# A two-layer graph kernel: layer 1's attention product in bfloat16 halves, leaky ReLU scores in one one-source step, and an end taken chunk by chunk

## The chip, the cores and the metric

The kernel runs on one core of one Trainium2 chip. The metric is the time of one execution on the device in microseconds (us), the median over several runs. Engines are named as in the profile: PE (TensorE matmuls), PEld (TensorE weight loads), DVE (VectorE), ACT (ScalarE), POOL (GpSimd), SP (the sync engine, which here only issues DMAs).

## What is computed

The input is `x` (2708 x 128), an adjacency matrix `adj` (2708 x 2708, zeros and ones, about 0.6% ones) and the small weights of two layers. Layer 0 normalizes, attends over neighbours and applies a layer norm. Layer 1, cut to what matters here:

```python
XW = X @ W                                  # 2708 x 128
s_col, s_row = XW @ a[0, :f], XW @ a[0, f:]
Z1  = leaky_relu(s_row[:, None] + s_col[None, :], 0.01)
den = exp(Z1)                               # 2708 x 2708
num = A @ den
att = where(num != 0, den / num, 0)
H   = A @ (att @ XW)
out = layernorm(x + H)
```

So layer 1 has three large products: `A @ den`, `att @ XW` and `A @ (...)`.

## The kernel before

The nodes are split in T = 22 tiles of 128 rows and NC = 6 chunks of 452 columns. `UNITS` is every pair (jt, c) of a tile and a chunk, 132 units, ordered by tile. Nodes are sorted by their scores first (ranks by counting, then gathers by index), which leaves `den` exactly separable for all but a window of a few tiles (`lo` to `hi`) around the kink of the leaky ReLU. So `num` of a unit is one product with precomputed block sums (`EX`, `tab`, line 1471) plus, in a loop on the engine over the window's tiles, products of `A` with the true `den` of these tiles (line 1478).

The main loop of layer 1 goes over v = 0 to 65, two units per v, three v per tile. Each engine has its own instruction stream and they meet at semaphores.

- PE, for v: `num(v)`: where v begins a tile, three registers are loaded from `win`; then for each of two PSUM banks the line 1471 product (it waits until ACT has read that bank for v-1, `s_ln`), then the loop over the window's tiles, four products each (two banks, den's two bfloat16 parts), then two tiny closing products (line 1482) whose end tells ACT that both banks are ready. After `num(v)` come the products `XWs[jt].T @ att` of the two units of v-2 (`LAG` = 2, line 1492), in float32, which add up over jt in PSUM banks 0 to 5.
- ACT, for v: the logarithm of both banks (line 589), at a tile's first v the exponential of the next window's scores (line 568), then the exponentials of the two units (line 595), which are the attention `exp(z - ln num)`.
- DVE, for v: for each unit u, the scores of unit u+2 (line 1122, one operation of two full inputs: `max(rb + .99 c, .01 rb)`, with .01 c added as ACT's bias), then the subtraction of the logarithm (line 1136). At a tile's first v it makes the next window's scores (lines 1052, 1056), at its second v the two halves of the window's `den` (lines 1067, 1069).
- The scores, attention and logarithms live in ring slots `tZ` (NZ = 7) and `tL` (NL = 3).
- POOL gathers `A`'s rows in order (line 411), waits for the block sums, and then gathers `XW`'s rows in order, 22 indirect DMAs of one tile each into `XWs`, which is the memory X (line 417). Then it waits for the end of the loop.

After the loop (before): all six chunks of `Y = (att @ XW).T` are copied from PSUM, half by DVE (line 1147), half by ACT (line 603); PE transposes them in six groups through two banks (line 1505), DVE and ACT copy the groups to `Y3` (lines 1156, 608), SP writes them to DRAM in two DMAs (lines 302, 305). DVE takes the minimum and maximum of Y (lines 1158, 1159) and `scale_of` makes a scale. POOL gathers Y's rows back in the original order (line 427) in four groups, DVE splits them in two half-precision parts (lines 759, 761), PE does the last large product (lines 1516, 1298), and DVE and POOL the layer norm.

Of the kernel before, what the change touches and what calls it, by code (L numbers as in the profile page):

```python
# [5 lines left out]
P = 128  # L6
N = 2708
T = 22
# [19 lines left out]
DENB = 3 * ((T + WN - 1) // WN)  # L28
# [55 lines left out]
def adj_resnorm2_kernel(nc, x, adjT, alpha, beta, W, a, rowk, out):  # L84
    with ExitStack() as ctx:
# [3 lines left out]
        def sem(name):  # L89
# [66 lines left out]
        den_b = R1[:, DEN0:DEN0 + NDEN * P].bitcast(BF16).rearrange("p (t c j) -> p t c j", t=NDEN, c=2)  # L156
# [3 lines left out]
        rb01 = R1[:, RB1:RB1 + N]  # L160
        emptied = R1[:, RB1:RB1 + T * D // 2].bitcast(BF16)
        tab = R1[:, RB1 + N:RB1 + N + N // 2].bitcast(BF16)
        fw = R1[:, RB1 + N + N // 2:RB1 + N + N // 2 + WN * P]
        fw3 = fw.rearrange("p (t j) -> p t j", t=WN)
        rest = RB1 + N + N // 2 + WN * P
# [3 lines left out]
        slots = [ring[:, 5, :], R1[:, rest:rest + RW]] + [AO[:, q * RW:(q + 1) * RW] for q in range(3)]  # L169
# [11 lines left out]
        onec, colsum = sm[:, 15:16], is0  # L181
        pm, top = sm[:, 16:17], sm[0:1, 17:18]
# [5 lines left out]
        c99, c01, isempty = rs, rrs, dis  # L188
# [45 lines left out]
        s_num, s_ln, s_z1, s_sub, s_att1, s_y = (sem(n) for n in ("s_num", "s_ln", "s_z1", "s_sub", "s_att1", "s_y"))  # L234
        s_empty, s_emptymm, s_rbm, s_rb01, s_c99, s_winset = (
            sem(n) for n in ("s_empty", "s_emptymm", "s_rbm", "s_rb01", "s_c99", "s_winset"))
        s_ypad, s_YTa, s_YTd, s_orow, s_YTT, s_Y3d, s_Y3a, s_yp = (
            sem(n) for n in ("s_ypad", "s_YTa", "s_YTd", "s_orow", "s_YTT", "s_Y3d", "s_Y3a", "s_yp"))
# [44 lines left out]
        def _(eng):  # L283
# [15 lines left out]
            q(x1d.rearrange("(t p) d -> p t d", p=P), AO3).then_inc(s_x1d, 16)  # L299
            sp.wait_ge(s_Y3d, 2)  # L300
            sp.wait_ge(s_Y3a, 1)
            q(Yv[:, 0:12, :], Y3[:, 0:12, :]).then_inc(s_Yd, 16)
            sp.wait_ge(s_Y3d, 3)
            sp.wait_ge(s_Y3a, 3)
# [12 lines left out]
        def _(eng):  # L317
# [119 lines left out]
        def _(eng):  # L437
# [117 lines left out]
            av.wait_ge(s_zt, 2)  # L555
# [3 lines left out]
            def den_exp(jt, wide):  # L559
# [5 lines left out]
                with eng.If(reg["wide"] == wide):  # L565
                    av.wait_ge(s_denz, 2 * (jt + 1))
                    part = den_f if wide else fw
                    S.activation(part, part, ACT.Exp).then_inc(s_dene, 1)
# [6 lines left out]
            for c, (c0, w) in enumerate(CH):  # L575
                av.wait_ge(s_blocks, 6 * (T - 1) + c + 1)
                av.wait_ge(s_rb01, 1)
                S.activation(tab[:, c0:c0 + w], PSALL[:, c, 0:w], ACT.Copy).then_inc(s_tabh, 1)
            for v in range(NV):
# [19 lines left out]
            av.wait_ge(s_y, NU)  # L599
            av.wait_ge(s_sub, NU)  # L600
            for c in range(1, NC, 2):
                c0, w = CH[c]
                S.activation(YT[:, c0:c0 + w], PSALL[:, c, 0:w], ACT.Copy).then_inc(s_YTa, 1)
            for g in range(1, len(GRP), 2):
                t0, nb = GRP[g]
                av.wait_ge(s_YTT, g + 1)
                av.wait_ge(s_YTd, 3)
                S.activation(Y3[:, t0:t0 + nb, :], PSALL[:, g % 2, 0:nb * P].rearrange("p (b d) -> p b d", b=nb),
# [4 lines left out]
        def _(eng):  # L613
# [941 lines left out]
```

## Time and profile before

| what | value |
|---|---|
| median of 3 runs | 824.22 us (824.03 to 824.93) |
| the profiled execution | 822.91 us, span of the trace 821.1 us |
| mean granted TensorE clock, share of full | 0.936 |
| busy, share of the span | PE 85%, DVE 79%, ACT 55%, PEld 47%, POOL 35% |
| main loop of layer 1, from the first line 1471 product to the last of line 1492 | 459.2 to 727.6 us |

The profile is of one execution. Busy shares are averages over stages of different kinds. Matmuls are pipelined and their ends are modelled, so that a row's length can be more than the distance to the next row of its engine: where it matters, distances between starts are used. "Issue" as the cause of idle time is time in which the engine waited for nothing that the profile shows.

### The profile page before, as it was taken

What the parts mean: (1) busy time and instruction counts of PE and PEld (TensorE: products, weight loads), DVE (VectorE), ACT (ScalarE), POOL (GpSimd) and SP (SyncE); (2) the same over time, 40 slices, a digit from 0 to 9 for tenths busy, and PEclk for the clock granted to TensorE, in tenths of its full rate; (3) what the DMA queues carried; (4) which work ended last, traced back from release to release, by engine and by line L of the source; (5) the groups of instructions that cost most, each with busy time, mean ns of one, the idle gap of its engine ahead of it and who ended that gap; (6) DMA issues with size and microseconds to landing.
All of it is one profiled execution on the core that took longest, in us unless ns stands there. A gap on an engine that the chain in (4) does not pass through costs nothing.

```text
span 821.1 us, 13449 instructions
## 1 busy us (share of the span) xinstructions
PE 700.3 (85%) x4380; PEld 383.9 (47%) x4380; DVE 649.5 (79%) x1428; ACT 448.6 (55%) x705; POOL 285.2 (35%) x294
## 2 busy tenths in 40 slices
PE   5599999999979888843799899999999999955895
PEld 5243334333438777732445344444444444433684
DVE  3599999999987799998866778776777777862584
ACT  2398888888851156785202466665666666740000
POOL 6378888777760211112820460000000000007431
PEclk9999999999977999955799999999999999996998
DMA  9953454980000000021970010000000000023110
GB/s 210 209 96 68 76 93 73 408 334 1 1 4 1 14 21 14 15 84 58 382 305 1 26 46 1 1 1 0 1 2 1 0 2 1 0 71 121 31 39 20
DMA packets 24552, 58.22 MB, mean 71 GB/s; under 512 B 2634, under 2 KB 13918, under 8 KB 24478
## 3 DMA queue, kind: packets, MB, share of 16 engines
q0 software_dynamic: 7744, 33.39, 16.0%
q1 hardware_dynamic: 16734, 23.92, 8.1%
q8 instruction: 37, 0.61, 0.3%
q14 instruction: 37, 0.30, 0.1%
HBM read 51.59 MB, written 20.96 MB: 88 GB/s over the span
## 4 chain that ended last, share of the span: by engine, by line
PE 53%; DVE 29%; issue 10%; POOL 3%; ACT 2%; DMA 2%; DVEq 0%; POOLq 0%; SPq 0%; ACTq 0%
PE PSALL L1492 14%; PE PSALL L1478 13%; PE PSALL L1298 7%; DVE ring L724 7%; DVE R L733 6%; PE PSALL L1411 5%; PE PSALL L1471 3%; DVE R L845 2%; POOL X L427 2%; PE PSALL L1278 2%; PE PSALL L1226 2%; DVE XN L845 1%; PE PSALL L1354 1%; PE PSALL L1516 1%; PE PSALL L1482 1%
## 5 line engine op out<-in xcount | busy, mean ns | idle before, releaser
L369 POOL TENSOR_TENSOR R<-R,ring 128x452 f32<-128x452 f32 (+1 forms) x126 | 151.6, 1204 | 33.2 <-ACT ring L462 31.5
L733 DVE SCALAR_TENSOR_TENSOR R<-ring,R 128x452 bf16<-128x452 f32 (+1 forms) x132 | 134.5, 1020 | 0.0
L1478 PE MATMUL PSALL<-AT,R 128*128 x516 | 117.4, 355 | 4.1 <-issue 1.4
L1278 PE MATMUL PSALL<-R,AO 128*128 128x452 bf16 (+2 forms) x396 | 99.5, 361 | 16.0 <-DVE R L733 15.0
L462 ACT ACTIVATE ring<-ring,sm 128x452 f32<-128x452 f32 (+1 forms) x132 | 88.5, 670 | 27.9 <-DVE ring L724 21.1
L1226 PE MATMUL PSALL<-XN 128*128 128x452 f16 (+2 forms) x396 | 99.2, 362 | 4.6 <-issue 4.2
L1298 PE MATMUL PSALL<-R,AT 128*128 128x256 f16 (+1 forms) x836 | 99.5, 280 | 0.0
L470 ACT ACTIVATE R<-ring,sm 128x452 bf16<-128x452 f32 (+1 forms) x132 | 88.6, 671 | 4.3
L1298 PEld LDWEIGHTS PSALL<-R,AT 128*128 128x128 bf16 (+1 forms) x836 | 82.6, 100 | 11.7 <-issue 0.2
L1492 PE MATMUL PSALL<-ring,X 128*128 128x452 f32 (+1 forms) x188 | 84.8, 567 | 0.0
L423 POOL MEMSET R<- 128x108 f32 x1 | 0.2, 188 | 237.4 <-PE PSALL L1492 237.4
L724 DVE TENSOR_TENSOR ring<-PSALL,AT 128x452 f32<-128x452 f32 (+1 forms) x132 | 81.0, 613 | 1.0 <-PE PSALL L1226 1.0
L1478 PEld LDWEIGHTS PSALL<-AT,R 128*128 x516 | 49.3, 96 | 65.1 <-issue 41.1
L595 ACT ACTIVATE ring<-ring,st 128x452 f32<-128x452 f32 x94 | 62.9, 670 | 25.4 <-DVE ring L1136 25.4
L1122 DVE SCALAR_TENSOR_TENSOR ring<-R,st 128x452 f32<-128x452 f32 x94 | 64.1, 682 | 0.0
L1278 PEld LDWEIGHTS PSALL<-R,AO 128*128 128x128 bf16 (+1 forms) x396 | 28.8, 98 | 73.2 <-DVE R L733 58.4
L1226 PEld LDWEIGHTS PSALL<-XN 128*128 128x128 f16 (+1 forms) x396 | 33.0, 97 | 51.1 <-DVE ring L724 27.8
L1411 PE MATMUL PSALL<-AT,X 128*128 128x452 bf16 (+1 forms) x264 | 52.9, 361 | 2.2 <-DVE X L984 2.2
L391 POOL TENSOR_TENSOR ln<-ln,sm 128x1 f32<-128x1 f32 (+1 forms) x22 | 13.7, 621 | 96.3 <-DVE ln L801 96.3
L529 ACT ACTIVATE XN<-R 128x128 bf16<-128x128 bf16 (+20 forms) x28 | 37.9, 1354 | 15.3 <-DVE R L845 13.8
L589 ACT ACTIVATE ring<-PSALL,sm 128x452 f32<-128x452 f32 x44 | 27.8, 632 | 26.9 <-PE PSALL L1482 26.9
L1492 PEld LDWEIGHTS PSALL<-ring,X 128*128 128x128 f32 x188 | 32.0, 189 | 19.5 <-issue 18.1
(247 smaller groups left out, 1099.7 us busy)
## 6 DMA issues: line engine op xcount, KB each, us to landing
AT<-in_adjT POOLq DMA_DIRECT2D x22, 677.0 KB, 7.5
ATd<-AT SPq DMA_DIRECT2D x2, 7447.0 KB, 31.0
XWd<-ring SPq DMA_DIRECT2D x11, 128.0 KB, 1.8
x1d<-AO SPq DMA_DIRECT2D x1, 1408.0 KB, 5.8
out<-ring SPq DMA_DIRECT2D x21, 64.0 KB, 1.5
Yd<-R SPq DMA_DIRECT2D x1, 768.0 KB, 3.7
Yd<-R SPq DMA_DIRECT2D x1, 640.0 KB, 4.1
AT<-ATd,idx POOLq DMA_INDIRECT x22, 9.7
```

Of the source, the lines that this page charges most:

```text
L369: i = G.tensor_tensor(ES_, ES_, z, ALU.add)
L462: S.activation(z, z, ACT.Exp, scale=bcol[0:rows, :]).then_inc(s_exp, 1)
L470: S.activation(fh, z, ACT.Identity, bias=mone[0:rows, :]).then_inc(s_exp, 1)
L724: V.tensor_tensor(z, PSALL[0:rows, b, 0:w], A_, ALU.mult).then_inc(s_z, 1)
L733: V.scalar_tensor_tensor(F[0:rows, RW:RW + w], z, 1.0, F[0:rows, 0:w], ALU.subtract, ALU.subtract).then_inc(s_low, 1)
L1122: V.scalar_tensor_tensor(z_of(u), rb[:, c0:c0 + w], c99[:, jt:jt + 1], rb01[:, c0:c0 + w], ALU.add, ALU.max).then_inc(s_z1, 1)
L1226: m = TE.matmul(PSALL[0:rows, b, 0:w], lh[:, jt * P:jt * P + rows], rh[:, c0:c0 + w], start=(k == 0), stop=(k == 2))
L1278: m = TE.matmul(PSALL[:, c, 0:w], half_[0:rows, jt, :], F[0:rows, o:o + w], start=(jt == 0 and k == 0), stop=(jt == T - 1 and k == 2))
L1298: ins = TE.matmul(PSALL[0:m, bank, 0:2 * D], AT[:, jt, it * P:it * P + m], parts[:, jt, :, :].rearrange("p c d -> p (c d)"), start=(jt == ...
L1411: m = TE.matmul(PSALL[:, c, 0:w], W3[q][:, t * P:(t + 1) * P], AT[:, t, c0:c0 + w], start=(t == 0 and q == 0), stop=(t == T - 1 and q == 1))
L1478: TE.matmul(PSALL[:, b, 0:w], d, AT[:, bass.ds(k, 1), c0:c0 + w].rearrange("p o j -> p (o j)"), start=False, stop=False)
L1492: TE.matmul(PSALL[:, c, 0:CH[c][1]], XWs[:, jt, :], z_of(u), start=(jt == 0), stop=(jt == T - 1)).then_inc(s_y, 1)
```

## The change

1. The product of line 1492 is done with two bfloat16 parts of each operand, three products per unit (high x high, high x low, low x high) in place of one float32 product. The high part of the attention is the upper half of each float32 word, read where it lies with a step of two elements; the low part is made by DVE (`attention_low`, one operation with two full inputs per unit) and written into the lower half of the same words. DVE does it for unit u-2 just before the scores of unit u+2.
2. XW is split likewise, by POOL: three operations per tile (128 x 128), written into the two halves of X's words. This stands in POOL's stream after the 22 gathers, and PE's product of tile jt waits for it (`s_xws`).
3. The scores become `max(rb' + .99 c, 0)` with `rb' = .99 rb`, one operation with one full input; what is left out, exp(.01 r), is a factor of the whole row and is multiplied onto Y at the end (`erb`, an exponential on ACT before the loop); exp(.01 c) falls out against `num`. The window's `den` is made by three operations of one input each (128 x 128), and its high half is again read in place, so that one operation is left in place of the two of lines 1067 and 1069.
4. The ring of scores grows from 7 slots to 8.
5. The end: DVE takes each chunk of Y out of PSUM with the factor, then its minimum and maximum, one chunk after the other, after the last `attention_low`; PE transposes into six banks as the chunks come; ACT copies groups 0 to 3, DVE groups 4 and 5 after the reductions. SP's first DMA waits for three of ACT's copies, the second for all.

The core of the diff:

```diff
+        XWh = X[:, :].bitcast(BF16).rearrange("p (t d c) -> p t d c", t=T, c=2)
-        NZ, NL = 7, 3
+        NZ, NL = 8, 3
 (POOL, after the gathers of XW)
+            for t in range(T):
+                gp.wait_ge(s_AT[t], 48)
+                if t:
+                    gp.wait_ge(s_xws, 3 * t)
+                G.tensor_copy(iota[:, :], XWs[:, t, :]).then_inc(s_xws, 1)
+                gp.wait_ge(s_xws, 3 * t + 1)
+                G.tensor_tensor(XWh[:, t, :, 0], XWs[:, t, :], iota[:, :], ALU.subtract).then_inc(s_xws, 1)
+                gp.wait_ge(s_xws, 3 * t + 2)
+                G.tensor_copy(XWh[:, t, :, 1], iota[:, :]).then_inc(s_xws, 1)
 (ACT)
-                    av.wait_ge(s_c99, 2)
-                    S.activation(z_of(u), z_of(u), ACT.Exp, bias=c01[:, jt:jt + 1]).then_inc(s_att1, 1)
+                    S.activation(z_of(u), z_of(u), ACT.Exp).then_inc(s_att1, 1)
 (DVE, window)
-                    V.tensor_tensor(fw3, cb3[:, jt, :]..., rsrt[:, bass.ds(where["base"], WN)]..., ALU.add)
-                    V.scalar_tensor_tensor(fw, fw, SLOPE, fw, ALU.mult, ALU.max).then_inc(s_denz, 1)
+                    for q in range(WN):
+                        V.tensor_scalar(den_w[:, s + q, :], cb3[:, jt, :], rsrt[:, q:T][:, bass.ds(where["base"], 1)],
+                                        r01[:, q:T][:, bass.ds(where["base"], 1)], ALU.add, ALU.max).then_inc(s_denz, 1)
...
 (DVE, units)
-                V.scalar_tensor_tensor(z_of(u), rb[:, c0:c0 + w], c99[:, jt:jt + 1], rb01[:, c0:c0 + w],
-                                       ALU.add, ALU.max).then_inc(s_z1, 1)
+                V.tensor_scalar(z_of(u), rb[:, c0:c0 + w], c99[:, jt:jt + 1], 0.0, ALU.add, ALU.max).then_inc(s_z1, 1)
+            def attention_low(u):
+                high, lower = halves_of(u)
+                dv.wait_ge(s_att1, u + 1)
+                V.tensor_tensor(lower, z_of(u), high, ALU.subtract).then_inc(s_alo, 1)
...
                 for u in (2 * v, 2 * v + 1):
+                    if u >= 2:
+                        attention_low(u - 2)
                     if u + 2 < NU:
                         attention_scores(u + 2)
 (DVE, end)
+            for u in range(NU - 2, NU):
+                attention_low(u)
+            for c, (c0, w) in enumerate(CH):
+                dv.wait_ge(s_y, NU - NC + c + 1)
+                V.tensor_tensor(YT[:, c0:c0 + w], PSALL[:, c, 0:w], erb[:, c0:c0 + w], ALU.mult).then_inc(s_YTd, 1)
+                dv.wait_ge(s_YTd, c + 1)
+                own.step(V.tensor_reduce(ends[:, c:c + 1], YT[:, c0:c0 + w], AX.X, ALU.min))
+                own.step(V.tensor_reduce(ends[:, NC + c:NC + c + 1], YT[:, c0:c0 + w], AX.X, ALU.max))
 (PE)
-                        TE.matmul(PSALL[:, c, 0:CH[c][1]], XWs[:, jt, :], z_of(u), ...)
+                        pe.wait_ge(s_alo, u + 1)
+                        pe.wait_ge(s_xws, 3 * (jt + 1))
+                        for k, (part, att) in enumerate(((1, high), (1, lower), (0, high))):
+                            m = TE.matmul(PSALL[:, c, 0:CH[c][1]], XWh[:, jt, :, part], att,
+                                          start=(jt == 0 and k == 0), stop=(jt == T - 1 and k == 2))
```

Before the loop the change also drops one DVE pass over 2708 columns (line 1001) and one over 2816 (line 1024), and scales `rb` in the pass that was there (line 999).

## Rows read from the trace of the kernel before

**Rows 1.** Timeline, v = 0: start us, length us, engine, line; no line 1492 yet.

```profile
462.07 0.11 PEld L1482 LDWEIGHTS PSALL<-ones,U 1*128 1x128 bf16 x2 [0.37 <-issue]
462.82 0.63 ACT L589 ACTIVATE R<-PSALL,sm 128x452 f32<-128x452 f32 x1
...
464.15 0.50 PEld L1478 LDWEIGHTS PSALL<-AT,R 128*128 x4 [0.49 <-issue]
...
466.00 0.11 PEld L1482 LDWEIGHTS PSALL<-ones,U 1*128 1x128 bf16 x2 [0.38 <-issue]
```

**Rows 2.** Timeline, v = 4, inside a tile, with the line 1492 product.

```profile
478.99 0.11 PEld L1482 LDWEIGHTS PSALL<-ones,U 1*128 1x128 bf16 x2 [0.38 <-issue]
479.12 1.78 PE L1492 MATMUL PSALL<-ring,X 128*128 128x452 f32 x4
479.74 0.63 ACT L589 ACTIVATE ring<-PSALL,sm 128x452 f32<-128x452 f32 x1
480.73 0.55 PE L1471 MATMUL PSALL<-R,AO 128*128 128x452 bf16 x2
480.95 0.64 PEld L1478 LDWEIGHTS PSALL<-AT,R 128*128 x4
481.12 1.77 PE L1478 MATMUL PSALL<-AT,R 128*128 x8
482.81 0.11 PEld L1482 LDWEIGHTS PSALL<-ones,U 1*128 1x128 bf16 x2 [0.37 <-issue]
```

**Rows 3.** Timeline, the end of the next v, which begins a tile.

```profile
487.30 0.11 PEld L1482 LDWEIGHTS PSALL<-ones,U 1*128 1x128 bf16 x2 [0.37 <-issue]
```

**Rows 4.** Timeline, v = 61, one window tile: ACT alone, then PEld alone.

```profile
711.09 0.63 ACT L589 ACTIVATE ring<-PSALL,sm 128x452 f32<-128x452 f32 x1
712.30 0.49 PEld L1478 LDWEIGHTS PSALL<-AT,R 128*128 x4 [0.44 <-issue]
```

**Rows 5.** Timeline, first and last gather of XW, and PE's first line 1492 product.

```profile
460.30 0.95 POOL L417 DMA_INDIRECT X<-XWd,idx  x1 [43.60 <-PE PSALL L1411]
...
470.95 1.78 PE L1492 MATMUL PSALL<-AO,X 128*128 128x452 f32 x4
...
489.01 1.21 POOL L417 DMA_INDIRECT X<-XWd,idx  x1 [0.30 <-issue]
```

**Rows 6.** Timeline of the last stage: the same 36 products after a pause and again.

```profile
748.82 6.75 PE L1516 MATMUL PSALL<-R,AT 128*128 128x256 f16 x36 [7.34 <-DVE R L761]
756.69 4.10 PE L1516 MATMUL PSALL<-R,AT 128*128 128x256 f16 x36 [1.12 <-DVE R L761]
```

**Rows 7.** Windows: PE, PEld, DVE, ACT, POOL busy (x), granted clock, DMA share, GB/s.

```profile
750.00:752.00 2.00, 2.00 (x12) 1.38 (x10) 0.00 (x0) 0.00 (x0) 1.69 (x2) 0.50 0.98 367
```

**Rows 8.** Groups by line and shape, DVE: busy us, mean ns.

```profile
L1122 DVE SCALAR_TENSOR_TENSOR ring<-R,st 128x452 f32<-128x452 f32 x78 | 53.2, 683 | 0.0
L1136 DVE TENSOR_TENSOR ring<-ring 128x452 f32<-128x452 f32 x31 | 19.4, 626 | 6.2 <-ACT ring L589 5.9
L1158 DVE TENSOR_REDUCE sm<-R 128x1 f32<-128x2816 f32 x1 | 3.1, 3075 | 0.0
L1022 DVE TENSOR_SCALAR R<-XN,sm 128x2816 f32<-128x2816 f32 x1 | 1.7, 1680 | 0.0
```

**Rows 9.** Groups by line: layer 0's DVE step beside POOL, 100 to 200 us; POOL's cast.

```profile
L733 DVE SCALAR_TENSOR_TENSOR R<-ring,R 128x452 bf16<-128x452 f32 x56 | 55.8, 996 | 0.0
...
L346 POOL CAST iota<-ring 128x128 bf16<-128x128 int32 x1 | 0.3, 290 | 0.1
```

**Rows 10.** Timeline of the end of the loop and what follows it.

```profile
719.60 0.11 PEld L1482 LDWEIGHTS PSALL<-ones,U 1*128 1x128 bf16 x2 [0.38 <-issue]
...
722.63 0.11 PEld L1482 LDWEIGHTS PSALL<-ones,U 1*128 1x128 bf16 x2 [0.37 <-issue]
...
733.78 0.36 SPq L305 DMA_DIRECT2D Yd<-R  x1
...
738.18 0.95 POOL L427 DMA_INDIRECT X<-Yd,idx  x1 [10.36 <-DMA Yd<-R]
```

More of the change, by code:

```diff
@@ L159, in adj_resnorm2_kernel @@
         RB1 = DEN0 + NDEN * P
[L160 removed]
+        erb = R1[:, RB1:RB1 + N]
         emptied = R1[:, RB1:RB1 + T * D // 2].bitcast(BF16)
         tab = R1[:, RB1 + N:RB1 + N + N // 2].bitcast(BF16)
[L163 to L165 removed]
+        rest = RB1 + N + N // 2
         EX = AO[:, 1408:2816].bitcast(BF16)
@@ L168, in adj_resnorm2_kernel @@
         cb3 = cb.rearrange("p (t j) -> p t j", t=T)
-        slots = [ring[:, 5, :], R1[:, rest:rest + RW]] + [AO[:, q * RW:(q + 1) * RW] for q in range(3)]
+        slots = [ring[:, 5, :], R1[:, rest:rest + RW], R1[:, rest + RW:rest + 2 * RW]] + [AO[:, q * RW:(q + 1) * RW] for q in range(3)]
         slots += [ring[:, q, :] for q in range(5)]
-        NZ, NL = 7, 3
+        NZ, NL = 8, 3
         tL, tZ = slots[0:NL], slots[NL:]
+        XWh = X[:, :].bitcast(BF16).rearrange("p (t d c) -> p t d c", t=T, c=2)
         YT = R1[:, 0:NP]
@@ L552, in _ @@
             row_sum(1, T - 1)
-            av.wait_ge(s_zt, 2)
+            av.wait_ge(s_rbm, 6)
+            S.activation(erb, rb[:, 0:N], ACT.Exp, scale=SLOPE / (1.0 - SLOPE)).then_inc(s_erb, 1)
+            av.wait_ge(s_zt, 1)
             S.activation(zt, zt, ACT.Exp).then_inc(s_eexp, 1)
@@ L565, in den_exp @@
                 with eng.If(reg["wide"] == wide):
-                    av.wait_ge(s_denz, 2 * (jt + 1))
-                    part = den_f if wide else fw
+                    av.wait_ge(s_denz, 3 * (jt + 1))
+                    s = T + jt % 2 * WN
+                    part = den_w[:, 0:T, :] if wide else den_w[:, s:s + WN, :]
                     S.activation(part, part, ACT.Exp).then_inc(s_dene, 1)
@@ L1158, in _ @@
-            own.step(V.tensor_reduce(up_y, YT, AX.X, ALU.min))
-            k = own.step(V.tensor_reduce(down_y, YT, AX.X, ALU.max))
-            dv.wait_ge(s_dve2, k)
-            V.scalar_tensor_tensor(pm, up_y, -1.0, down_y, ALU.mult, ALU.max).then_inc(s_pm, 1)
-            scale_of(1, (PSALL[0:1, 2, 0:P], PSALL[:, 2, 0:1]), 1.0, up_y, down_y)
+            for u in range(NU - 2, NU):
+                attention_low(u)
+            ends = ln[:, :, :].rearrange("p s q -> p (s q)")
+            dv.wait_ge(s_z1, NU)
@@ new lines, in _ @@
+            dv.wait_ge(s_erb, 1)
+            for c, (c0, w) in enumerate(CH):
[4 more added lines that the diff above has]
+                own.step(V.tensor_reduce(ends[:, NC + c:NC + c + 1], YT[:, c0:c0 + w], AX.X, ALU.max))
+            ends_ok = own.n
@@ new lines, in _ @@
+            V.memset(orow, 1.0).then_inc(s_orow, 1)
+            dv.wait_ge(s_dve2, ends_ok)
+            k = own.step(V.scalar_tensor_tensor(ends[:, 0:NC], ends[:, 0:NC], -1.0, ends[:, NC:2 * NC], ALU.mult, ALU.max))
+            dv.wait_ge(s_dve2, k)
+            V.tensor_reduce(pm, ends[:, 0:NC], AX.X, ALU.max).then_inc(s_pm, 1)
+            for g, (t0, nb) in enumerate(GRP[4:6]):
+                dv.wait_ge(s_YTT, g + 5)
+                V.tensor_copy(Y3[:, t0:t0 + nb, :], PSALL[:, g + 4, 0:nb * P].rearrange("p (b d) -> p b d", b=nb)
+                              ).then_inc(s_Y3d, 1)
@@ L1474, in num @@
                         at = nc.s_assert_within(k + reg["off"], 0, NDEN - 1, skip_runtime_bounds_check_because="a window tile, or one of all")
-                        for part in range(2):
-                            d = den_b[:, bass.ds(at, 1), part, :].rearrange("p o j -> p (o j)")
+                        for part in (1, 0):
+                            d = den_h[:, bass.ds(at, 1), :, part].rearrange("p o j -> p (o j)")
                             for b, c0, w in pair:
```

150 lines of the change are left out of this document (58 added, 92 removed).

## The prediction

> **What bounds the kernel now.** I read first the busy shares. PE leads with 85%, and the loop over v is a third of the span, so by the page alone PE's products would be the bound and a shorter product at line 1492 would be time won. The chain of waits says the same: it steps from line 1478 to line 1492 and back. The timeline of single v says otherwise, and the forecast rests on it.
>
> Take the start of the closing weight loads of line 1482 as the clock of a v. Inside a tile, a v takes 482.81 - 478.99 = 3.82 us [rows 2]. ACT reads the two banks; its second logarithm ends at 479.74 + 0.63 = 480.37, that is 1.38 after the start. PE's first weight load of line 1478 is at 480.95, 0.58 later. From there to the next line 1482 it is 1.86, for two window tiles of some 0.98 and 0.88 each: the four weight loads of a tile take 0.50 (0.125 per pair of load and product), and the rest is the engine's loop, since four products of about 0.2 fill less. So one v is 1.38 + 0.58 + 1.86 = 3.82, without the product of line 1492 in the sum. Line 1492 runs from 479.12 to 480.73, in the time in which PE waits for ACT anyway; it ends only just in time.
>
> Two groups tell that this is no accident. In v = 61 ACT is late: the logarithm ends at 711.72, and line 1478 begins at 712.30, again 0.58 later [rows 4]; products do not set it, ACT's end does. And in v = 0 there is no product of line 1492 at all. The logarithm ends at 463.45, 1.38 after the start, line 1478 comes 0.70 later, and the v takes 466.00 - 462.07 = 3.93 [rows 1]: not faster with the product taken away altogether, but 0.11 slower. A v that begins a tile takes 487.30 - 482.81 = 4.49 [rows 2, 3], since three register loads stand ahead of its products on PE's stream. The loop is thus a ring of PE's closing products, ACT's logarithms and PE's own instruction stream, and the change shortens none of these three.
>
> **The change, part by part.** The sum is made against the profiled execution, 822.91 us with a span of 821.1; the median of the runs is 1.3 above it.
>
> *The product itself.* Four half products (float32, two passes each unit) with a start-to-start time of 1.61 per v become six of about 0.2 (eight take 1.77 with a gap of the loop in them, [rows 2]), so 1.2. It ends at about 1.3 after the start in place of 1.75, and ACT's second logarithm ends at 1.38: PE waits 0.1 longer for ACT. Worth nothing by the ring above. The nearest row for a PE that waits there is v = 0, with 3.93 in place of 3.82 [rows 1]. I take half of this, 0.06, for the 42 two-tile v inside a tile: **+2.5** (0 to +5). At a tile's start the register loads stand behind two more pairs, 2 x 0.125 = 0.25; how much of it shows is not in the trace, so half for 20 of them: **+2.5** (0 to +5).
>
> *XW's split on POOL.* This is the largest term. POOL's stream is in order, and the splits stand behind all 22 gathers. These start at 460.30 because the block sums use X until then, and go out one per 1.25 us at best (0.95 and a pause of 0.30); the last starts at 489.01 and takes 1.21 [rows 5]. Before, PE's first product at 470.95 needed only the first gathers. Now it needs the split of tile 0: end of the gathers between 460.3 + 22 x 1.25 = 487.8 and 490.2, say 489.0 (DVE is idle in the stall and disturbs POOL less); then three POOL operations of 128 columns, of at least 0.29, the length of a cast of that size [rows 9], and with the waits between them some 1.7 together. So 490.7 in place of 470.95: **+19.7** (17.7 to 21.7). Behind that product on PE is all of `num(3)`; DVE and ACT can only finish the units of v up to 2. Nothing of it comes back later, since the ring has no slack that a full queue could use up. The later tiles' splits (1.7 us each against 12 us per tile) are in time.
>
> *The clock.* PE then has stood for 20 us. After 7.3 us without work, 36 products took 6.75 us at a granted clock of 0.50, the 1.2 GHz level, and 4.10 when next done [rows 6, 7]. I take this 2.65 as the price: **+2.6** (0 to 5).
>
> *DVE.* Per unit, the scores go from 0.68 to about 0.4 (half a column each cycle as in line 1022: 1680 ns for 2816 columns, where two inputs would take 3075 like line 1158) and `attention_low` adds 0.63 like line 1136 [rows 8]. By distance between starts, 0.60 + 0.54 becomes 0.33 + 0.54 + 0.54, 6 x 1.41 = 8.5 per tile in place of 6.8; the window goes from 2.25 to about 1.2. Some 10.2 with the register loads, in a period of 12.1. The order matters more, counted from line 1482 with the distances above: subtraction 1 begins 0.88 after the start of v, then `attention_low`, scores, subtraction 2 at 2.3, ACT's second exponential at 2.95 to 3.62, and ACT is free for the next logarithm at 4.03 (3.82 + 0.21). Hidden by 0.4 us, and at a new tile, where the window's scores come first, likewise. In the last seven v one window tile makes the v shorter, 3.03 at the end [rows 10], and ACT is the bound; there the later subtraction puts the cycle at 3.33. With 0.2 for each of the seven, **+1.5** (0 to 3). `attention_low` runs a whole v ahead of its product, so PE does not wait for it.
>
> *POOL against DVE.* Layer 0's line 733 takes 996 ns beside POOL's additions, where line 1122 of the same shape takes 683 alone: 0.31 more for an operation with two full inputs [rows 8, 9]. The splits last some 22 x 1.7 = 37 us, nine v, with four such DVE operations each. Cover is 0.4 per v on the ACT side. Take **+2** (0 to 12). The Trainium skill (page "SBUF — State Buffer", section "SBUF: two separate sides") has this as an exclusive lock held for the whole operation. By that rule each meeting would cost up to one whole POOL operation, 0.3 to 0.5 here, 12 in all at worst; the trace agrees in kind.
>
> *Before the loop.* The passes of lines 1001 and 1024 (4.7 us of DVE) go, but PE's block sums run without a break until the loop, and the new exponential on ACT lies in idle time: 0.
>
> *The end.* Before, the second DMA is issued at 733.78, 11.15 after the last line 1482 at 722.63, and the gathers start at 738.18, 4.4 after it [rows 10]; the minimum and maximum (2 x 3.08) lie under the DMA. Now DVE, in order, does the last `attention_low` until about 4.1 after line 1482 (logarithm, subtraction, exponential, low part of the last unit), and then six times: out of PSUM 0.65, minimum 0.54, maximum 0.54 (452 columns at line 1158's rate plus its fixed part, [rows 8]) = 1.73, so 10.4. Groups 4 and 5 are copied after that: 14.5 + 0.35 of small steps + 1.1 = 16.0 in place of 11.15. The second DMA then goes alone and should land some 0.8 sooner. **+4.1** (2.5 to 5). The reductions were free under the DMA; now they stand ahead of it.
>
> Sum: 19.7 + 2.6 + 2.5 + 2.5 + 1.5 + 2 + 4.1 = 34.9; 822.9 + 34.9 = 857.8 for a profiled execution and **859** for the median.
>
> **The rivals.** *The products do bound the loop.* PE's busy share and the chain of waits speak for it, v = 0 and v = 61 against it. Then every v gets 0.41 to 0.47 shorter, 66 x 0.47 = 31 won; the two terms of 2.5 and POOL's 2 fall away: 859 - 31 - 7 = 821, not slower. It decides from 0.57 won per v on, with the other terms as they are. 7%.
>
> *PE reads a stepped bfloat16 no faster than float32.* A pass over float32 words takes 0.38 (half of 1.61/2), the new operands are spread over words as wide, and no row has a stepped operand. Then six passes are 2.3, line 1492 ends at 2.45, line 1478 can begin 0.7 to 0.75 later than now: 60 x 0.74 = +45, so 902. 8%. The Trainium skill (same page, section "Door 1: The DMA port swizzle", its note on lines of 16 bytes) says that a step of up to eight bfloat16 elements is free. By that rule this rival's term would be 0; no run here shows it yet.
>
> *DVE becomes the bound.* The low part is written with a step, which no long row shows. 6 x (0.33 + 0.54 + x) + 1.7 + 0.5 passes 12.1 at x = 0.78. For x = 1.0 a tile takes 13.4, 20 x 1.3 = +26: 885. 10%.
>
> The rest, 75%, is the forecast, of its own range 846 to 871: the bounds above, not all at one end.
>
> **The numbers.** From 840 to 890 leaves out most of the first two rivals and the tail of the third. About 0.2% (1.6 us) is what a measurement can tell from no change. Faster 0.05 and same 0.02 come from the first rival; all else is slower.
>
> **What the profile after would show.** (a) PE idle from about 471 to 490.7, released by POOL, and a granted clock of 0.50 behind it. If the first product of line 1492 comes before 480, the largest term is wrong. (b) Inside a tile a v still takes 3.8 to 3.95, with line 1478's first load 0.58 to 0.70 behind ACT's second logarithm; 3.5 would be the first rival, 4.5 and over with long line 1492 rows the second. (c) DVE's low part at about 0.63, DVE idle before each subtraction. (d) The second DMA of Y about 16 after the last line 1482. (e) The scores at about 0.4.

## The result and the profile after

The changed kernel takes 850.49 us (median of 8 runs, 849.51 to 851.56) against 824.13 us for the kernel before (8 runs, 823.25 to 825.64): a ratio of 1.0318, with a 95% interval of 1.0307 to 1.0329. It is 26.4 us slower. Its profiled execution took 849.88 us with a span of 848.1, 27.0 more than the span of before.

The lines have moved: 1492 is now 1505, the closing 1482 is 1493, the window products 1478 are 1489, EX/tab 1471 is 1482, ACT's logarithm 589 is 610, the scores are 1123, the low part of the attention is 1129, the subtraction is 1144. The start of a v is again its closing load.

**The start of the loop.** Timeline of the changed kernel, TensorE's loads and products, and POOL (start us, length us):

```profile
462.69 0.11 PEld L1493 LDWEIGHTS PSALL<-ones,U 1*128 1x128 bf16 x2 [0.38 <-issue]
...
466.62 0.11 PEld L1493 LDWEIGHTS PSALL<-ones,U 1*128 1x128 bf16 x2 [0.37 <-issue]
...
488.72 0.95 POOL L422 DMA_INDIRECT X<-XWd,idx  x1 [0.30 <-issue]
489.66 0.31 POOL L433 CAST iota<-X 128x128 bf16<-128x128 f32 x1
...
490.55 0.32 POOL L437 COPY X<-iota 128x128 bf16<-128x128 bf16 x1
491.01 2.42 PE L1505 MATMUL PSALL<-AO,X 128*128 128x452 bf16 x6 [20.25 <-POOL X L437]
...
496.26 0.11 PEld L1493 LDWEIGHTS PSALL<-ones,U 1*128 1x128 bf16 x2 [0.38 <-issue]
```

The first v takes 3.93 us, as in [rows 1]. The first attention product starts at 491.01, behind 20.25 us of idle time that POOL's last copy of tile 0 ends; before it was 470.95 [rows 5]. The last gather is where it was, at 488.72 against 489.01, and the three operations of a split need 1.34 us. Then the clock: windows of the changed kernel (busy us and count of PE, PEld, DVE, ACT, POOL, then the granted clock, the DMA share and GB/s):

```profile
484.00:494.00 10.00, 2.98 (x9) 1.09 (x10) 0.53 (x1) 0.00 (x0) 7.92 (x15) 0.50 0.15 39
494.00:496.00 2.00, 2.00 (x9) 0.87 (x7) 0.00 (x0) 0.00 (x0) 1.60 (x5) 0.67 0.00 0
495.00:496.00 1.00, 1.00 (x6) 0.44 (x4) 0.00 (x0) 0.00 (x0) 0.85 (x3) 0.84 0.00 0
496.00:500.00 4.00, 3.88 (x20) 1.58 (x18) 2.85 (x5) 2.43 (x5) 3.31 (x8) 1.00 0.00 0
```

TensorE had done nothing for 20 us and starts at the 1.2 GHz level (0.50 is that level; 0.67 and 0.84 are means over stretches in which the clock rises, so it rose after 495). The six products take 2.42 us, where the same six take 1.37 below. From the first product to the next closing it is 496.26 - 491.01 = 5.25 us, where the kernel before needed 475.18 - 470.95 = 4.23: the clock costs 1.0.

**Inside a tile.** Timeline of the changed kernel, TensorE and ACT's second logarithm, beside [rows 2]:

```profile
573.31 0.11 PEld L1493 LDWEIGHTS PSALL<-ones,U 1*128 1x128 bf16 x2 [0.37 <-issue]
...
573.45 1.37 PE L1505 MATMUL PSALL<-AO,X 128*128 128x452 bf16 x6
...
574.06 0.63 ACT L610 ACTIVATE ring<-PSALL,sm 128x452 f32<-128x452 f32 x1
...
575.28 0.49 PEld L1489 LDWEIGHTS PSALL<-AT,R 128*128 x4 [0.44 <-issue]
...
577.15 0.11 PEld L1493 LDWEIGHTS PSALL<-ones,U 1*128 1x128 bf16 x2 [0.38 <-issue]
```

The logarithm ends at 574.69, 1.38 after the start, the window's first load comes 0.59 later, and 1.87 after that the next v: 3.84 against 3.82. From v = 3 up to the start of v = 60, the kernel before takes 231.65 us and the changed one 728.68 - 496.26 = 232.42. The product is shorter (1.37 against 1.78), DVE does a third more operations (140 against 102 in 560 to 640 us, busy for 65.5 us against 58.3), and 57 v differ by 0.8 us in all.

**DVE.** Groups by line and shape, 560 to 700 us (busy us, mean ns):

```profile
L1129 DVE TENSOR_TENSOR ring<-ring 128x452 bf16<-128x452 f32 x36 | 23.8, 662 | 0.0
L1123 DVE TENSOR_SCALAR ring<-R,st 128x452 f32<-128x452 f32 x32 | 14.3, 446 | 0.0
```

**The end**, beside [rows 10]. Timeline of the changed kernel:

```profile
745.54 0.11 PEld L1493 LDWEIGHTS PSALL<-ones,U 1*128 1x128 bf16 x2 [0.37 <-issue]
...
749.76 0.60 DVE L1158 TENSOR_TENSOR R<-PSALL,R 128x452 f32<-128x452 f32 x1
750.40 0.62 DVE L1160 TENSOR_REDUCE ln<-R 128x1 f32<-128x452 f32 x1
...
751.47 0.62 DVE L1158 TENSOR_TENSOR R<-PSALL,R 128x452 f32<-128x452 f32 x1
...
761.57 0.36 SPq L310 DMA_DIRECT2D Yd<-R  x1
...
765.14 0.98 POOL L445 DMA_INDIRECT X<-Yd,idx  x1 [14.20 <-DMA Yd<-R]
```

One chunk of Y out of PSUM, its minimum and its maximum: 751.47 - 749.76 = 1.71 for each of six. The second store goes out 16.03 after the last closing (11.15 before), the gathers begin 19.60 after it (15.55 before). From there to the end both kernels need the same 82.9 us.

The 27.0 us are thus: 0.6 at the loop's start (462.69 against 462.07), 20.5 in v = 0 to 2, 0.8 in the next 57 v, 1.1 in the last six, 4.05 at the end. The 0.6 can't be told from chance: where the code ahead of the loop is the same, in the runs below, the loop starts between 461.25 (e8) and 463.51 (e2). The 20.5 are net of 0.9 that is won: v = 1 takes 4.82 us before and 3.95 after.

**The last six v.** Of their 1.1 us, 0.8 lie in a single v, from 731.52 to 735.65 (4.13 against 3.34):

```profile
731.52 0.11 PEld L1493 LDWEIGHTS PSALL<-ones,U 1*128 1x128 bf16 x2 [0.38 <-issue]
...
733.05 0.62 ACT L610 ACTIVATE R<-PSALL,sm 128x452 f32<-128x452 f32 x1
```

ACT's first logarithm begins 1.53 after the closing, where it begins 0.21 after it in most v, and 0.74 in the same v of the kernel before (710.57 after 709.83): ACT is still busy with the exponential that DVE's later subtraction released.

### The profile page after: what moved, and what is told of

It reads as the page before. It is cut to its first block, busy times and chain, and to the rows that moved or that the text cites. A ratio compares the mean times of both kernels' runs of the same rounds, so it can differ in the third digit from the quotient of the medians.

```text
span 848.1 us, 13941 instructions
## 1 busy us (share of the span) xinstructions
PE 688.9 (81%) x4512; PEld 374.0 (44%) x4512; DVE 675.3 (80%) x1574; ACT 438.7 (52%) x704; POOL 315.1 (37%) x360
## 4 chain that ended last, share of the span: by engine, by line
PE 44%; DVE 32%; issue 13%; POOL 5%; ACT 2%; DMA 1%; DVEq 0%; POOLq 0%; SPq 0%; ACTq 0%
PE PSALL L1489 12%; PE PSALL L1505 8%; PE PSALL L1309 7%; DVE ring L737 7%; DVE R L746 6%; PE PSALL L1422 5%; PE PSALL L1482 3%; POOL X L422 3%; DVE R L858 2%; POOL X L445 2%; PE PSALL L1289 2%; PE PSALL L1237 2%; DVE XN L858 1%; PE PSALL L1365 1%; PE PSALL L1525 1%
## 5 line engine op out<-in xcount | busy, mean ns | idle before, releaser
L1489 PE MATMUL PSALL<-AT,R 128*128 x516 | 121.3, 357 | 11.0 <-issue 3.7
L480 ACT ACTIVATE ring<-ring,sm 128x452 f32<-128x452 f32 (+1 forms) x132 | 88.5, 670 | 27.9 <-DVE ring L737 21.1
L1309 PE MATMUL PSALL<-R,AT 128*128 128x256 f16 (+1 forms) x836 | 101.6, 284 | 0.0
L615 ACT ACTIVATE ring<-ring 128x452 f32<-128x452 f32 (+1 forms) x81 | 46.9, 579 | 46.6 <-DVE ring L1144 46.6
L610 ACT ACTIVATE R<-PSALL,sm 128x452 f32<-128x452 f32 x88 | 53.4, 633 | 19.0 <-PE PSALL L1493 18.7
L1505 PE MATMUL PSALL<-ring,X 128*128 128x452 bf16 (+1 forms) x243 | 56.7, 362 | 0.0
L1505 PE MATMUL PSALL<-AO,X 128*128 128x452 bf16 (+1 forms) x153 | 37.7, 372 | 21.0 <-POOL X L437 20.2
L1129 DVE TENSOR_TENSOR ring<-ring 128x452 bf16<-128x452 f32 (+1 forms) x81 | 54.6, 674 | 0.1
```

The source lines that it names most:

```text
L480: S.activation(z, z, ACT.Exp, scale=bcol[0:rows, :]).then_inc(s_exp, 1)
L610: S.activation(l_of(u), PSALL[:, 6 + u % 2, 0:CH[UNITS[u][1]][1]], ACT.Ln, bias=tiny).then_inc(s_ln, 1)
L1309: ins = TE.matmul(PSALL[0:m, bank, 0:2 * D], AT[:, jt, it * P:it * P + m], parts[:, jt, :, :].rearrange("p c d -> p (c d)"), start=(jt == ...
L1489: TE.matmul(PSALL[:, b, 0:w], d, AT[:, bass.ds(k, 1), c0:c0 + w].rearrange("p o j -> p (o j)"), start=False, stop=False)
L1505: m = TE.matmul(PSALL[:, c, 0:CH[c][1]], XWh[:, jt, :, part], att, start=(jt == 0 and k == 0), stop=(jt == T - 1 and k == 2))
```

## The experiments

All are edits of the changed kernel or of the one before, and the diffs are shortened; times are medians, differences are taken between medians, and ratios are to the kernel before on the same chip. Its median there was 824.13 us for e1 to e4, 824.89 for e5 to e7, 824.52 for e8 and e9, 824.41 for e10 and e11, so that a difference between two of these groups is uncertain by about 1 us; where it matters, the traces' own distances stand beside it.

**e1: the splits between the gathers.** POOL's two loops become one:

```diff
-for t in range(T): gather(t)
-for t in range(T): split(t)
+for g in range(T + 3):
+    if g < T: gather(g)
+    if g >= 3: split(g - 3)
```

> The changed kernel with POOL's work ahead of the loop in another order: gather of tile g of XW, then the split of tile g-3, instead of all twenty gathers and then twenty splits. Theory (the stall of v=0 to 2 is the wait until POOL, behind its gathers, has split tile 0): the first product of an attention tile goes back from 491.0 us to about 471 or before, the clock stays at 1.00 through 496 us, and the time falls by 20 to 21 us, from 850.5 to about 830 us. Each gather behind the third is later by the splits put between, at most 17 x 1.3 us, which is ahead of its use (a tile is used each 12 us). Inside the loop the period of v stays at 3.8 us. Rival (the stall comes from the product's six readings of the split halves or from DVE's attention tiles): the time stays at 850.

Measured: 829.41 us, ratio 1.0060 (1.0045 to 1.0075), so 21.1 less than the changed kernel. (There are 22 tiles, not twenty.) Timeline of e1, POOL and TensorE:

```profile
466.05 0.32 POOL L434 CAST iota<-X 128x128 bf16<-128x128 f32 x1
...
467.22 0.37 POOL L438 COPY X<-iota 128x128 bf16<-128x128 bf16 x1
...
470.85 1.38 PE L1506 MATMUL PSALL<-AO,X 128*128 128x452 bf16 x6
```

Windows of e1, where the changed kernel stood still:

```profile
484.00:496.00 12.00, 11.15 (x55) 4.60 (x54) 11.74 (x23) 7.13 (x14) 10.91 (x17) 1.00 0.09 24
```

The split of tile 0 is done at 467.6, before anything wants it; the product starts without an idle bracket, within 0.1 us of where the kernel before has it, and the clock stays up. The stall was an order on one queue, and the rival falls. Its price is best read here: the first product comes 20.2 us earlier than in the changed kernel, and from it to the next closing it is 4.21 in place of 5.25, together 21.2, where 21.1 were measured. This splits the price of the clock too: 0.34 of it lies ahead of the EX/tab load, 0.70 between the window's first load and the closing, so the window's products paid most of it.

**e2: one product of three**, in e1:

```diff
-for k, (part, att) in enumerate(((1, high), (1, lower), (0, high))):
+for k, (part, att) in enumerate(((1, high),)):
```

> The kernel of e1_between, which leaves out two of the three products of each attention tile with XW (low x high and high x low), so its output is less exact: two instructions of TensorE a v instead of six. Theory (a v is the ring of ACT's second logarithm, the window tiles and the closing products; the y product fits into ACT's time): the same time as e1_between within 1.5 us, v inside a tile 3.8 us. Rival (TensorE's products bound the loop): each v of 59 shorter by four instructions x 0.2 us, up to 47 us in all, at least 25.

Measured: 828.59 us, ratio 1.0046 (1.0030 to 1.0061), 0.8 less than e1. In 560 to 640 us TensorE's records fill 64.1 of 80 us (74.3 in the changed kernel), and nothing comes of it. E2's waits in 560 to 640 us (idle us, times, longest) say why:

```profile
PE PSALL L1483 <- ACT R L611: 9.5, 19, 1.2
```

TensorE now waits openly for ACT's logarithm where the product had stood.

**e7: the products twice**, in e4 (below), twelve instructions a v:

```diff
-in enumerate(((1, high), (1, lower), (0, high))):
+in enumerate(((1, high), (1, lower), (0, high)) * 2):
```

> The kernel of e4_both with each attention tile's three products issued twice, which doubles that term of the output: twelve instructions a v instead of six, 1.37 us more of TensorE. Theory (the product of a v runs beside ACT's logarithms and costs nothing until it ends later than the release of the window's products, 1.97 us after the closing; six end at 1.34): twelve end at 2.7, 0.75 us late, so v goes from 3.82 to about 4.6 and the time from 822.8 to 863 to 870 us. Rival (products cost their full time): 59 x 1.37 = 81 us more, 904. Rival (hidden altogether behind ACT and DVE): 823.

Measured: 854.35 us, ratio 1.0359 (1.0342 to 1.0377), 31.6 more than e4; I had said 40 to 47. Timeline of e7:

```profile
546.89 0.11 PEld L1495 LDWEIGHTS PSALL<-ones,U 1*128 1x128 bf16 x2 [0.37 <-issue]
...
547.02 1.38 PE L1507 MATMUL PSALL<-AO,X 128*128 128x452 bf16 x6
...
548.24 1.34 PE L1507 MATMUL PSALL<-ring,X 128*128 128x448 bf16 x6
...
549.62 1.43 PEld L1491 LDWEIGHTS PSALL<-AT,R 128*128 x8
...
551.42 0.11 PEld L1495 LDWEIGHTS PSALL<-ones,U 1*128 1x128 bf16 x2 [0.37 <-issue]
```

Now the products end last (549.58), the window's first load follows at 2.73 in place of 1.97, and a v takes 4.53 in place of 3.84. A v that begins a tile had taken 4.35 and takes 4.54 too: it had more room, and this is what I had left out (38 x 0.70 + 19 x 0.19 = 30; from v = 3 to 59 the trace has 28.3 more). So six products have about 0.5 us of cover inside a tile, and beyond it every 0.1 us counts.

**e3: the reductions behind the evacuations**, in the changed kernel:

```diff
 for c, (c0, w) in enumerate(CH):
     V.tensor_tensor(YT[:, c0:c0 + w], PSALL[:, c, 0:w], ...)
-    V.tensor_reduce(... ALU.min ...); V.tensor_reduce(... ALU.max ...)
 (copies of groups 4 and 5 of transposed Y)
+for c, (c0, w) in enumerate(CH):
+    V.tensor_reduce(... ALU.min ...); V.tensor_reduce(... ALU.max ...)
```

> The changed kernel with DVE's last work in another order: all six evacuations of transposed Y first, then the pairs of minimum and maximum. Theory (the second store of Y stands behind the six reductions of 1.7 us that come between the evacuations of groups 3 and 4): the issue of the second store comes about 10 us after the last closing product instead of 16.0, and the time falls by 6 us, to about 844. The reductions then end beside the store and the gather. Rival (the reductions do not stand on the path, the end waits for ACT's copies or the transposes): within 1 us of 850.

Measured: 843.52 us, ratio 1.0236 (1.0221 to 1.0252), 7.0 less. (What the expectation calls the evacuations of groups 3 and 4 is those of the six chunks of Y.) Timeline of e3:

```profile
744.92 0.11 PEld L1494 LDWEIGHTS PSALL<-ones,U 1*128 1x128 bf16 x2 [0.37 <-issue]
...
749.12 3.30 DVE L1158 TENSOR_TENSOR R<-PSALL,R 128x452 f32<-128x452 f32 x6
...
754.27 0.36 SPq L310 DMA_DIRECT2D Yd<-R  x1
...
758.58 0.98 POOL L445 DMA_INDIRECT X<-Yd,idx  x1 [8.26 <-DMA Yd<-R]
```

The store goes out 9.35 after the last closing (16.03 before the edit, 11.15 in the kernel before the change), the gathers begin 13.66 after it. The twelve reductions run to 760.5 beside store and gathers and delay nobody.

**e4: both edits.** 

> The edits of e1_between and e3_ends_last together in the changed kernel. If the two places are all that the change costs beside some 2 us in the loop, 850.5 - 20.5 - 6.3 = 823.7 us, within 0.3% of the kernel before (824). If another cost is behind one of the two stalls, it shows as a time above 826.

Measured: 822.77 us (11 runs), ratio 0.9985 (0.9975 to 0.9995). With both orders mended nothing is left of the 26.4 us; the 1.4 us by which it is faster than the kernel before are less than single runs of either differ by. This is a balance, not the absence of other costs: in e4's trace the last six v still take 1.1 us more than before and the 57 v 0.5 more, while v = 0 to 2 take 0.8 less and the gathers begin 1.9 sooner after the last closing (13.65 against 15.55).

**e9: POOL's share made larger**, in e4: the first cast of each tile from the fourth on seven times.

```diff
+for e in range(6 if t >= 3 else 0):
+    G.tensor_copy(iota[:, :], XWs[:, t, :]).then_inc(s_xws, 1)
```

> The kernel of e4_both in which POOL does the first cast of each tile of XW from the fourth on seven times over (102 casts more, about 40 us of POOL beside the loop's first third to half). Theory (POOL's copies only stretch DVE's operations beside them, 0.66 to 0.73 us of attention_low and 0.45 to 0.52 of the scores, and DVE has 18% of slack, so nearly all of it is hidden): 822.8 plus 0 to 2 us. Rival (DVE and POOL exclude each other, and the product's split costs what POOL is busy): up to 0.4 us for each cast, plus 10 to 40 us.

Measured: 822.16 us, ratio 0.9981 (0.9965 to 0.9998): nothing, with 19 x 6 = 114 casts more (102 in the expectation was a miscount). Groups by line of e9, POOL in 470 to 620 us and DVE in 490 to 590 us:

```profile
L437 POOL CAST iota<-X 128x128 bf16<-128x128 f32 x114 | 54.9, 482 | 6.5
...
L1135 DVE TENSOR_TENSOR ring<-ring 128x452 bf16<-128x452 f32 (+1 forms) x31 | 22.9, 738 | 0.0
```

The casts take 482 ns where one took 0.31 us beside an idle DVE (489.66 in the changed kernel), and DVE's low part goes from 662 to 738 ns: 55 us of casts stand beside the loop, and DVE's slack takes what they cost it. The Trainium skill (page "SBUF — State Buffer", section "SBUF: two separate sides") has an exclusive lock for the whole instruction where DVE reads two inputs from SBUF, as the low part does, and POOL reads SBUF too; the lengthening seen here, 0.08 and 0.17 us on average, stays under the length of one operation, and does not decide between a lock and a sharing.

**e5: the last window tile outside the loop.** If v is a ring, it can be shortened. In e4, the window's last tile is taken out of TensorE's register loop and written bank by bank, so that bank 6 is closed before bank 7's products:

```diff
-with Fori(lo, hi) as k: window(k, both banks)
-close(6); close(7)
+if lo < hi - 1: with Fori(lo, hi - 1) as k: window(k, both banks)
+window(hi - 1, bank 6); close(6); window(hi - 1, bank 7); close(7)
```

> The kernel of e4_both with TensorE's share of a v written otherwise: the last tile of the window stands outside the engine's loop, the products of bank 6 and their closing first and then those of bank 7, and the register loop is one pass shorter. Theory (v is a ring: ACT's first logarithm waits for the closing of bank 6, which the old order issues behind both banks' products): ACT starts up to two products and some of the loop's issue earlier, 0.5 to 0.8 us a v, so 57 x 0.3 to 0.5 = 17 to 30 us less in all where DVE (about 10.5 us a tile, 3.5 a v) sets the new bound. Rival (what bounds a v is TensorE's own time): the period stays at 3.8 and the time at 822.8 within 3 us.

Measured: 816.10 us, ratio 0.9887 (0.9870 to 0.9903), 6.7 less than e4 (6.8 in v = 3 to 59 of the traces): the loop does give way, but by a third of what I expected. Timeline of e5; the closing of bank 6 of this v is at 546.36:

```profile
547.17 0.64 ACT L611 ACTIVATE R<-PSALL,sm 128x452 f32<-128x452 f32 x1
...
548.62 0.51 PEld L1491 LDWEIGHTS PSALL<-AT,R 128*128 x4 [0.25 <-issue]
...
549.97 0.09 PEld L1496 LDWEIGHTS PSALL<-ones,U 1*128 1x128 bf16 x1 [0.27 <-issue]
```

**e8: one product of three in e5.** I read the small gain as TensorE's: its records fill 76.6 of 80 us (560 to 640 us).

> The kernel of e5_peel, which leaves out two of the three products of each attention tile with XW (its output is less exact), as e2_one_product does of e1_between. Theory (with the peeled window TensorE's own work bounds a v: 96% busy, 3.60 us inside a tile, because the product and the EX/tab products behind it now end where the window could start): four instructions less shorten a v until ACT or DVE bounds it, 3.6 to about 3.4, so 4 to 12 us less than 816.1. Rival (the ring still bounds a v there too, the six products are hidden): 816 within 2 us, as the same cut gave 0.8 us in e2_one_product.

Measured: 814.61 us, ratio 0.9877 (0.9854 to 0.9900), 1.5 less than e5 (0.8 in v = 3 to 59 of the traces), so the reading fell. Windows of e8:

```profile
560.00:640.00 80.00, 64.89 (x292) 24.01 (x290) 69.39 (x150) 50.73 (x87) 0.00 (x0) 1.00 0.00 1
```

and its timeline, with bank 6 closed at 544.65:

```profile
545.46 0.64 ACT L611 ACTIVATE R<-PSALL,sm 128x452 f32<-128x452 f32 x1
...
546.15 0.10 PEld L1485 LDWEIGHTS PSALL<-R,AO 128*128 128x128 bf16 x1 [0.48 <-ACT R L611]
...
546.90 0.50 PEld L1491 LDWEIGHTS PSALL<-AT,R 128*128 x4 [0.66 <-issue]
...
548.21 0.09 PEld L1496 LDWEIGHTS PSALL<-ones,U 1*128 1x128 bf16 x1 [0.27 <-issue]
```

Twelve us of TensorE's records are gone and a v stays 3.56 (3.61 in e5). In both, ACT's second logarithm ends 1.45 after bank 6 is closed, then 0.80 pass before the window's first load, and 1.3 to the next closing. The last of the three came down from 1.86, but the other two rose, from 1.38 and 0.59: the peeled form has a branch more on TensorE's stream, and it stands behind the wait for the logarithm. The release itself is quick: in e8 the logarithm ends at 546.10 and the second EX/tab load is at 546.15; of the 0.75 from there to the window's load (0.54 in e4, 576.30 to 576.84) the profile has 0.66 as idle with nothing waited for. I read this as TensorE's instruction stream, which e10 puts to the test.

**e10: that stream in another order**, in e4. The branch comes ahead of the wait, then the peeled tile, and the loop last:

```diff
+if lo < hi:
+    for b in (6, 7): wait for ACT's logarithm; EX/tab(b); window(hi - 1, b)
+    if lo < hi - 1: with Fori(lo, hi - 1) as k: window(k, both banks)
+    close(6); close(7)
```

> The kernel of e4_both with one window tile (the last) in front of the register loop, in this order: branch, EX/tab product and window products of bank 6, the same of bank 7, then the register loop over the remaining tiles with both banks, then both closings. Theory (in e4_both 0.59 and in e5_peel 0.8 us of each v pass between the end of ACT's second logarithm and the first window load, in which TensorE's queue does branches and registers; the branch now lies ahead of the wait for the logarithm, and the loop's entry lies beside products already issued): v inside a tile from 3.83 to between 3.3 and 3.55 (DVE has 10.4 us of work a tile of three), 57 x 0.3 to 0.5 = 17 to 28 us less than 822.8, so 795 to 806 us. Rival (that gap is the passing of the semaphore and the weights, not of register work): within 3 us of 816, as e5_peel. Rival (DVE already bounds at 87% busy): 812 to 816.

Measured: 802.29 us, ratio 0.9742 (0.9726 to 0.9758), 20.5 less than e4. Timeline of e10, TensorE's loads:

```profile
568.34 0.11 PEld L1498 LDWEIGHTS PSALL<-ones,U 1*128 1x128 bf16 x2 [0.37 <-issue]
...
569.49 0.10 PEld L1486 LDWEIGHTS PSALL<-R,AO 128*128 128x128 bf16 x1
569.69 0.29 PEld L1493 LDWEIGHTS PSALL<-AT,R 128*128 x2
...
571.69 0.11 PEld L1498 LDWEIGHTS PSALL<-ones,U 1*128 1x128 bf16 x2 [0.37 <-issue]
...
576.97 0.10 PEld L1486 LDWEIGHTS PSALL<-R,AO 128*128 128x128 bf16 x1 [0.90 <-ACT R L611]
```

A v is 3.35, and no idle time stands between the product and the window: now TensorE's work bounds the v inside a tile. From the EX/tab load to the window's it is 0.20 where it was 0.54 and 0.75, so that time was no passing of a signal. The edit does two things at once, though: the branch lies ahead of the wait, and bank 6's window products need only the first logarithm, so that the window begins at 569.69, as the second one ends (569.72). No run parts the two.

The v that begin tiles take about 3.9 to 4.1 here. That is not DVE: ACT's first logarithm begins 0.21 after the closing in them as in the others (575.24 after 575.03), and what is longer is the way to the EX/tab load, 1.94 in the v that starts at 575.03, against 1.15 inside a tile. It is 1.83 to 1.93 in e4 too, and TensorE's three register loads stand there; no run moves them.

DVE does bound e10 in another stretch, while POOL splits XW, up to 525.6 us. Windows of e10, in that stretch and later:

```profile
478.00:530.00 52.00, 46.66 (x237) 20.53 (x236) 51.74 (x97) 31.12 (x58) 42.86 (x67) 1.00 0.08 20
568.00:640.00 72.00, 69.72 (x368) 31.92 (x366) 68.39 (x148) 48.55 (x88) 0.00 (x0) 1.00 0.01 1
```

DVE has no idle time there, ACT's logarithms begin 0.4 to 1.8 after the closing, and 15 v from 474.24 take 59.4 us, where 15 v from 568.34 take 53.7. POOL's split, which costs nothing in e4 and e9, thus costs e10 up to 6 us; e10 without it wasn't run.

**e6 and e11: the kernel before with the same edits of e5 and e10.** They ask what the shorter product is worth once the ring is shorter.

> The kernel before with the same peeled window tile. Theory: its float32 product is done 1.75 us after the closing where the changed kernel's is done after 1.34, and the window's products can't start before; so the ring can shorten less here than in e5_peel: by 0.1 to 0.4 us a v, 6 to 20 us. Rival (the slack of the float32 product is as good): the same gain as e5_peel has over e4_both.

> The kernel before with the same order of a v. Its float32 products of an attention tile end 1.78 us after they start against 1.37, and in e6_before_peel the window began the moment they ended. Theory (with the ring shortened the product stands in the chain of TensorE): it gains less than the changed kernel does, 0 to 0.25 us a v: 810 to 824 us. Rival (the form of the product is of no account): the same gain as e10_first has over e4_both.

Measured: e6 823.37 us, ratio 0.9977 (0.9966 to 0.9987); e11 808.40 us, ratio 0.9814 (0.9798 to 0.9829). Timeline of e6:

```profile
548.19 1.78 PE L1505 MATMUL PSALL<-ring,X 128*128 128x452 f32 x4
...
550.01 1.05 PEld L1478 LDWEIGHTS PSALL<-AT,R 128*128 x6
```

Windows of e11:

```profile
560.00:640.00 80.00, 80.00 (x344) 37.40 (x342) 63.92 (x112) 54.82 (x91) 0.00 (x0) 1.00 0.01 1
```

In e6 the float32 product ends at 549.97, and the window's load follows at once: it is the product that decides, and e6 gains 1.5 us where e5 gained 6.7. In e11 nearly every v takes 3.75 (those with a window of three tiles 4.5), with TensorE's records without a gap (80.00 of 80 us), 0.40 more than e10 inside a tile; the product is 0.41 longer. But e11 has 3.75 at a tile's start as well, where e10 needs about 4.0, and beside POOL's splits e10 is the slower of the two (15 v in 59.4 us against 56.2), so of 57 x 0.40 = 23 us only 3.9 remain.

| kernel | us | v = 3 to 59, us | a v inside a tile |
|---|---|---|---|
| before | 824.13 | 231.65 | 3.82 |
| changed | 850.49 | 232.42 | 3.84 |
| e4, both orders mended | 822.77 | 232.16 | 3.84 |
| e7, twelve products | 854.35 | 260.43 | 4.54 |
| e5 / e6, peeled tile | 816.10 / 823.37 | 225.35 / 230.04 | 3.60 / 3.93 |
| e8, e5 with one product | 814.61 | 224.57 | 3.57 |
| e10 / e11, peeled tile first | 802.29 / 808.40 | 211.56 / 215.43 | 3.35 / 3.75 |

## Why the prediction was right, point by point

The forecast was 859 with a range of 840 to 890 and slower at 0.93; it came out at 850.5. The large terms' mechanisms held, and the sum was 8 us too large. In the prediction's order, forecast and measured:

- **XW's split on POOL, +19.7: measured +20.1** (491.01 against 470.95; 490.7 was forecast). The gathers' end at 489.67 against 489.0 and a split of 1.34 against 1.7 offset each other. The 20.1 contain two things that were not forecast and nearly cancel, the 0.6 us by which the loop begins later and the 0.9 by which v = 1 is shorter. e1 shows the cause, and has the term at 20.2.
- **The clock, +2.6: measured +1.0.** The level was right, 0.50. The term was mis-sized: I took the loss of a group of 36 products as the price, but here only six products and the EX/tab and first window products behind them met the lower level before the clock rose, after 495. Beside e1 it is 0.34 us up to the EX/tab load and 0.70 in the window.
- **Two-tile v, +2.5, tile starts, +2.5, POOL against DVE, +2: measured +0.8 together.** This is the term that made the sum too large. I gave a v half of the 0.11 by which v = 0 was longer; but the window's first load still comes 0.59 behind the logarithm when the product is shorter, so there was nothing to give. The 0.25 at a tile's start were hidden likewise. POOL stretched DVE's operations (in 498 to 528 us the low part took 755 ns, later 662). Two v there are longer, by 0.23 and 0.4 us, with ACT's logarithms about as much late; whether this is POOL's doing isn't shown, for e9 has no such v beside three times as much of POOL's work, which costs nothing there. Where the ring is shorter, it does cost (e10).
- **The last v, +1.5: measured +1.1.** Here the size is in part luck. The cause is of the forecast's kind, a later subtraction that makes ACT late, but I had 0.2 in each of seven v, and the trace has 0.8 in one, 0.35 in another and nothing over 0.05 in the rest.
- **The end, +4.1: measured +4.05**, the store at +16.03 against the forecast 16.0. e3 shows the cause: without the reductions ahead of it, 7.0 us come back, more than the change had cost there: the store's 9.35 lie below the 11.15 of the kernel before.

The rivals: that the **products bound the loop** is refuted three ways (e2, e8, and the 0.8 us of the 57 v), and e7 gives the cover that they have, about 0.5 us a v. That **TensorE reads a stepped bfloat16 no faster than float32** is refuted by six products in 1.37 us, the first load of 97 ns like the last; the sum had them at 1.2 from start to start, and the trace has 1.20. The Trainium skill (page "SBUF — State Buffer", section "Door 1: The DMA port swizzle") says that such a step is free, and the trace agrees within 3%: its mean is 363 ns for 452 columns, where the EX/tab product without a step has 353. That **DVE becomes the bound** is refuted for this kernel: the low part is 0.66 us and not 1.0, DVE is busy 65.5 of 80 us. Once the ring is shorter it becomes true beside POOL's splits (51.74 of 52 us in e10).

Some steps of the recorded working are wrong and change no verdict. A float32 pass is 1.61/4 = 0.40 us and not 0.38, which makes the second rival's term some 8 us larger. The third rival's sum has 2.2 us of window and register loads where the forecast's 10.2 has 1.7, so its threshold would be 0.86 and not 0.78. And the one-input step of line 1022 takes 0.6 ns a column; line 1158, set against it as one of two inputs, is a reduction of one. The 0.4 for the scores came out at 0.446.

The ring stood on two rows of the kernel before, v = 0 and v = 61 [rows 1, 4]. What I had not seen in it is that its middle term, 0.58 us, was for the most part not the passing of a signal (0.05 us in e8) but time in which TensorE's stream issues nothing; e5 made it longer with one branch more, and e10, with the branch moved and the banks taken one by one, all but removed it.

## What to carry to other kernels

Ask of a new operation on a queue not how long it takes but what stands ahead of it: 1.3 us of split cost 20, and twelve reductions of 0.5 us cost 7, both only through their order, and both were free in another order. A share of 96% busy is no bound: leave out most of the suspected work (e2, e8) or double it (e7) before you believe it, for only what ends last counts. When a shorter instruction yields nothing, look for the ring that hides it, and ask which of its terms is work and which is an engine's own instruction stream behind a wait; here a branch ahead of the wait and a tile ahead of the loop, bank by bank, were worth 20 us, and only with the ring so shortened did the shorter product count. And what costs nothing beside an engine with slack (POOL's split in e4) has a price once the slack is gone (e10).

## What the runs showed of the hardware

- TensorE reads a bfloat16 operand at every second place of its row about as fast as one without a step: 363 ns against 353 for 452 columns.
- After 20 us without work, TensorE's granted clock was 0.50 from the first product at 491.0 until 495 and 1.00 from 496 on, and the v took 1.0 us more than in e1.
- A POOL cast of 128 columns takes about 0.3 us alone and 482 ns beside a busy DVE (e9), and DVE's 662 ns operation takes 738: both lose, DVE less.
- On TensorE's stream, 0.54 us (e4) and 0.75 us (e8, one branch more) pass between the EX/tab load and the window's first load behind a register loop's entry, and 0.20 us where neither stands between them (e10).
- Evacuations of 452 columns alone follow each other at 0.55 us (3.30 for six), with two reductions each at 1.71.
